# FFN of a Mamba block: gate and up over three PSUM banks, gate base a pass ahead, one side bank

## What was changed

Gate and up get three separate banks. 16 slots of a group (gate and up of 8 passes) rotate over them, the last slot apart; `gate_base`, `up_base`, `gate_diff` and `up_diff` replace two shared semaphores. TensorE's pass becomes: up base of f, gate base of f+1, side piece, gate differences, z matmuls of f-1, up differences, down projection of f-1, side piece. ScalarE takes the base silu of f+1 in pass f. On VectorE the low part of the sum moves from the start of the pass to behind the first product's low part. `side` becomes one bank, its pieces are spread over other q, and each now waits for the readers of the one before.

```diff
@@ -876,10 +876,10 @@
         rstd = sb("rstd", [P, TT])
         xr = staged(2, 2, [TT, DM], "p (a b) -> p a b")
 
-        gu_ps = ctx.enter_context(nc.psum_tensor("gu_ps", [P, 2, 512], F32))
+        gu_ps = [ctx.enter_context(nc.psum_tensor(f"gu_ps{i}", [P, 512], F32)) for i in range(3)]
         z_ps = ctx.enter_context(nc.psum_tensor("z_ps", [P, 2, 512], F32))
         o_ps = ctx.enter_context(nc.psum_tensor("o_ps", [P, 2, 512], F32))
-        side = ctx.enter_context(nc.psum_tensor("f_side", [P, 2, 512], F32))
+        side = ctx.enter_context(nc.psum_tensor("f_side", [P, 512], F32))
 
...
+        BANK = (0, 1, 2, 0, 1, 2, 0, 1, 2, 0, 1, 2, 0, 1, 2, 1)
+
+        def gate_bank(f):
+
+            return gu_ps[BANK[2 * f]]
+
+        def up_bank(f):
+
+            return gu_ps[BANK[2 * f + 1]]
+
+        def bank_free(m, f, t):
+
+            slot = 2 * f + t
+            older = [i for i in range(slot) if BANK[i] == BANK[slot]]
+            back = 0 if older else 1
+            last = older[-1] if older else max(i for i in range(2 * FC) if BANK[i] == BANK[slot])
+            return (silu_ready, a_ready)[last % 2], 2 * (FC * (m - back) + last // 2) + 2
+
         PIECES = 2 * FC
+        FLIP, FLIP_LOW = (0, 1), (1, 2)
+        LOGITS, HX, HX_LOW = 4, (6, 8), (7, 9)
+        SELECT, PICK, RW = 11, (12, 14), (13, 15)
+        NORM, NORM_OUT = 13, 6
...
+            def silu_of(f, at, k):
+                act.wait_ge((gate_base, gate_diff)[k], at + 1)
+                if begun(2 * at + k - 1):
+                    act.wait_ge(a_ready, 2 * at + k - 1)
+                nc.scalar.activation(silu[:, k], gate_bank(f)[:, :], ACT.Silu).then_inc(silu_ready, 1)
+
+            def high_of_a(at, k):
+                act.wait_ge(a_ready, 2 * at + k + 1)
+                if begun(at):
+                    act.wait_ge(z_done, at)
+                nc.scalar.activation(a_parts[:, k, 0], a[:, k], ACT.Copy).then_inc(ah_ready, 1)
+
             def main(m, par, edge):
                 act_on, tail_on, prep_on, norm_on = on(edge)
                 for f in range(FC):
                     at = FC * m + f
                     if f > 0 and act_on or f == 0 and tail_on:
                         high_of_sum(at - 1)
-                    for k in range(2):
-                        if act_on:
-                            act.wait_ge((base_done, diff_done)[k], at + 1)
-                            if begun(2 * at + k - 1):
-                                act.wait_ge(a_ready, 2 * at + k - 1)
-                            nc.scalar.activation(silu[:, k], gu_ps[:, 0], ACT.Silu).then_inc(silu_ready, 1)
-                            act.wait_ge(a_ready, 2 * at + k + 1)
-                            if begun(at):
-                                act.wait_ge(z_done, at)
-                            nc.scalar.activation(a_parts[:, k, 0], a[:, k], ACT.Copy).then_inc(ah_ready, 1)
-                        if k == 1 and act_on and f in (1, 2):
+                    if act_on:
+                        high_of_a(at, 0)
+                    if tail_on:
+                        tail(m - 1, 2 * f)
+                    if act_on:
+                        silu_of(f, at, 1)
+                    if f < FC - 1 and act_on:
+                        silu_of(f + 1, at + 1, 0)
+                    if f == FC - 1 and prep_on:
+                        silu_of(0, at + 1, 0)
+                    if prep_on:
+                        prep(m + 1, 1 - par, 2 * f)
+                    if act_on:
+                        high_of_a(at, 1)
+                        if f in (1, 2):
                             if begun(3 * m):
                                 act.wait_ge(zm_step, 3 * m)
                             act.wait_ge(mask_done, 2 * m + f)
-                            nc.scalar.activation(z_mask[:, f - 1], side[:, 1], ACT.Copy).then_inc(mask_ready, 1)
-                        if f == 2 and k == 1:
-                            nc.scalar.preload_act_table_set("natural_log_exp_and_others")
-                        if tail_on:
-                            tail(m - 1, 2 * f + k)
-                        if prep_on:
-                            prep(m + 1, 1 - par, 2 * f + k)
-                        if norm_on:
-                            norm(m + 2, 2 * f + k)
+                            nc.scalar.activation(z_mask[:, f - 1], side[:, :], ACT.Copy).then_inc(mask_ready, 1)
+                    if f == 2:
+                        nc.scalar.preload_act_table_set("natural_log_exp_and_others")
+                    if tail_on:
+                        tail(m - 1, 2 * f + 1)
+                    if prep_on:
+                        prep(m + 1, 1 - par, 2 * f + 1)
+                    if norm_on:
+                        norm(m + 2, 2 * f + 1)
 
             nc.scalar.preload_act_table_set("natural_log_exp_and_others")
             for q in range(PIECES):
@@ -1099,6 +1140,7 @@
                 prep(0, 0, q)
             for q in range(PIECES):
                 norm(1, q)
+            silu_of(0, 0, 0)
             over_groups(main)(act)
...
-                if q in (13, 14, 15):
+                if q in PICK:
 
                     if begun(FC * (s - 1)):
-                        dve.wait_ge(diff_done, FC * (s - 1))
-                    k = 0 if q == 13 else 1
+                        dve.wait_ge(up_diff, FC * (s - 1))
+                    k = PICK.index(q)
                     dve.wait_ge(pick_done, 2 * s + k + 1)
-                    for part in ((0, 1), (0,), (1,))[q - 13]:
+                    for part in range(2):
                         for t in range(2):
                             dve.wait_ge(hxl_ready, 2 * s + t + 1)
-                            nc.vector.tensor_tensor(hm[:, par, part, k, t], side[:, 0], hx[:, part, t].bitcast(F32),
+                            nc.vector.tensor_tensor(hm[:, par, part, k, t], side[:, :], hx[:, part, t].bitcast(F32),
                                                     ALU.mult).then_inc(hm_ready, 1)
 
             def norm(s, q):
@@ -1205,7 +1247,7 @@
...
                 for f in range(FC):
                     at = FC * m + f
-                    if f > 0 and act_on or f == 0 and tail_on:
-                        low_of_sum(at - 1)
                     for k in range(2):
                         if act_on:
-                            dve.wait_ge(silu_ready, 2 * at + k + 1)
+                            dve.wait_ge(silu_ready, 2 * at + (2 if k else 1))
+                            dve.wait_ge((up_base, up_diff)[k], at + 1)
                             if begun(at):
                                 dve.wait_ge(aw_step, 3 * at)
                                 dve.wait_ge(al_ready, 2 * at)
-                            nc.vector.tensor_tensor(a[:, k], silu[:, k], gu_ps[:, 1], ALU.mult).then_inc(a_ready, 1)
+                            nc.vector.tensor_tensor(a[:, k], silu[:, k], up_bank(f)[:, :], ALU.mult).then_inc(a_ready, 1)
                             dve.wait_ge(ah_ready, 2 * at + k + 1)
                             if begun(at):
                                 dve.wait_ge(z_done, at)
                             nc.vector.tensor_tensor(a_parts[:, k, 1], a[:, k], a_parts[:, k, 0].bitcast(F32),
                                                     ALU.subtract).then_inc(al_ready, 1)
+                        if k == 0 and (f > 0 and act_on or f == 0 and tail_on):
+                            low_of_sum(at - 1)
                         if tail_on:
                             tail(m - 1, 2 * f + k)
                         if prep_on:
@@ -1292,56 +1335,87 @@
                 return last
 
...
-                    k = q - 13
+                if q in PICK:
+                    k = PICK.index(q)
                     if k == 0:
                         pe.wait_ge(select_l, s + 1)
                     else:
-                        pe.wait_ge(hm_ready, 8 * s + 4)
-
-                    mm(side[:, 0], expand[:, k], select_t[:, 0], True, True).then_inc(pick_done, 1)
-                    if k == 1:
                         pe.wait_ge(rw_ready, 2 * s + 1)
-                    elif begun(2 * s):
-                        pe.wait_ge(mask_ready, 2 * s)
+                    mm(side[:, :], expand[:, k], select_t[:, 0], True, True).then_inc(pick_done, 1)
+                if q in RW:
+                    k = RW.index(q)
+                    pe.wait_ge(hm_ready, 8 * s + 4 * (k + 1))
                     for part in range(2):
-                        last = mm(side[:, 1], half[:, k], select_t[:, part], part == 0, part == 1)
+                        last = mm(side[:, :], half[:, k], select_t[:, part], part == 0, part == 1)
                     last.then_inc(rw_done, 1)
+
+            def base(m, par, f, t):
+
+                cols = slice(f * P, (f + 1) * P)
+                if f == 0 and t == 0:
+                    pe.wait_ge(xh_ready, 2 * MC * (m + 1))
+                    pe.wait_ge(xl_ready, MC * (m + 1))
+                    pe.wait_ge(hm_ready, 8 * m + 4)
```

(153 more changed lines are left out.)

## The program it belongs to

```python
    def _L0_ffn_ref(hidden_states, gate_w, w_gate, w_up, w_down, A1, B1, A3, B3, A2, B2):
        import jax, jax.numpy as jnp
        import numpy as np
        E = 8
        TOPK = 2
        SCALE = 2.0
        B, S, D = hidden_states.shape
        x = hidden_states.reshape(-1, D)
        N = x.shape[0]
        probs = jax.nn.softmax(x @ gate_w.T, axis=-1)
        vals, idx = jax.lax.top_k(probs, TOPK)
        rw = vals / jnp.sum(vals, axis=-1, keepdims=True)
        weight = jnp.zeros((N, E), x.dtype).at[jnp.arange(N)[:, None], idx].add(rw)
        common_w1 = x @ w_gate.T
        common_w3 = x @ w_up.T
        d1 = jnp.einsum('enr,efr->enf', jnp.einsum('nd,erd->enr', x, A1), B1) * SCALE
        d3 = jnp.einsum('enr,efr->enf', jnp.einsum('nd,erd->enr', x, A3), B3) * SCALE
        act = jax.nn.silu(common_w1[None] + d1) * (common_w3[None] + d3)
        out = jnp.einsum('ne,enf->nf', weight, act) @ w_down.T
        z = jnp.einsum('enf,erf->enr', act, A2)
        out = out + jnp.einsum('ne,enr,edr->nd', weight, z, B2) * SCALE
        return out.reshape(B, S, D)
    x = L0_attn_x            # (16, 512, 256) float32
...
    x = x + _layernorm(_L0_ffn_ref(_layernorm(x, axis=-1), L0_ffn_gate_w, L0_ffn_w_gate, L0_ffn_w_up, L0_ffn_w_down, L0_ffn_A1, L0_ffn_B1, L0_ffn_A3, L0_ffn_B3, L0_ffn_A2, L0_ffn_B2), axis=-1)
    return x
```

## The kernel as it stood

| | before |
|---|---|
| time, median of 3 | 3602.21 us (3600.44 to 3608.99) |
| span of the profiled execution | 3602.6 us |
| TensorE busy over the span | 3017.0 us (84%) |
| VectorE busy over the span | 2974.4 us (83%) |
| first gate matmul of the FFN starts | 2209.12 us |
| 2450 to 2600 us: TensorE busy, granted clock | 143.32 of 150 us, 0.98 |
| 3045 to 3060 us: TensorE busy, granted clock | 12.05 of 15 us, 0.77 |

### Profiler output for the unedited kernel

One profiled execution on the slowest core, in us unless ns is written; L12 is line 12 of the kernel. 1 busy time (PEld: TensorE's weight loads), 2 busy tenths in 40 slices (PEclk: granted clock), 3 DMA queues, 4 the chain that ended last, 5 costly groups with the idle time before them and its releaser, 6 DMA issues. The chain is left out here.

```text
span 3602.6 us, 55412 instructions
## 1 busy us (share of the span) xinstructions
PE 3017.0 (84%) x16928; PEld 2375.1 (66%) x16928; DVE 2974.4 (83%) x4312; ACT 1774.1 (49%) x2862; POOL 1607.6 (45%) x1717
## 2 busy tenths in 40 slices
PE   5877887887787788788788656999999999999998
PEld 3565666666665666566666544777777777777776
DVE  2999999999999999999999975666666666666665
ACT  5655655655565565565566424433343333333343
POOL 2554464455355345445545421444344444344444
PEclk8999999999999999999999886999999999999999
DMA  1000000000000000000000010000000000000000
GB/s 39 13 1 18 7 13 19 7 18 14 16 9 13 18 7 13 18 8 13 18 1 13 12 73 20 12 19 18 24 18 19 18 19 18 19 18 19 24 12 18
DMA packets 53522, 61.30 MB, mean 17 GB/s; under 512 B 2592, under 2 KB 52000, under 8 KB 52704
## 3 DMA queue, kind: packets, MB, share of 16 engines
q1 hardware_dynamic: 53216, 57.41, 5.0%
HBM read 40.62 MB, written 16.78 MB: 16 GB/s over the span
## 5 line engine op out<-in xcount | busy, mean ns | idle before, releaser
L547 DVE TENSOR_TENSOR_SCAN stage<-stage,bx_ps 128x512 f32<-128x512 f32 x1024 | 1234.2, 1205 | 33.8 <-PE bx_ps L590 31.9
L304 POOL TENSOR_SCALAR stage<-u_t,bc 128x512 f32<-128x512 f32 x1024 | 694.3, 699 | 1007.0 <-PE bx_ps L590 736.6
L590 PE MATMUL ht_ps<-ident,stage 128*128 128x128 f32 x4096 | 663.1, 287 | 331.9 <-DVE stage L547 250.4
L436 ACT ACTIVATE stage<-delta,a_neg 128x512 f32<-128x512 f32 x1024 | 679.0, 716 | 211.2 <-DVE stage L547 201.8
L590 PEld LDWEIGHTS ht_ps<-ident,stage 128*128 128x128 f32 x4096 | 490.5, 147 | 409.0 <-DVE stage L547 385.2
L994 POOL TENSOR_TENSOR stage<-stage 128x512 f32<-128x512 f32 x256 | 330.8, 1292 | 839.2 <-DVE stage L1258 839.2
L590 PEld LDWEIGHTS bx_ps<-ident,stage 128*128 128x128 f32 x4096 | 514.5, 148 | 284.3 <-issue 234.0
L590 PE MATMUL bx_ps<-ident,stage 128*128 128x128 f32 x4096 | 656.9, 285 | 47.4 <-POOL stage L304 47.4
L533 DVE SCALAR_TENSOR_TENSOR y_acc<-ht_ps,bc,y_acc 128x512 f32<-128x512 f32 x960 | 693.7, 723 | 0.9 <-PE ht_ps L590 0.8
L1262 DVE TENSOR_TENSOR f_a_parts<-stage,f_a_parts 128x512 fp32r<-128x512 f32 x256 | 291.6, 1139 | 223.2 <-ACT f_a_parts L1080 223.2
L1080 ACT ACTIVATE f_a_parts<-stage 128x512 fp32r<-128x512 f32 x256 | 161.8, 632 | 384.0 <-DVE stage L1258 291.5
(11 more groups left out here) (153 smaller groups left out, 4069.0 us busy)
## 6 DMA issues: line engine op xcount, KB each, us to landing
stage<-x_between SPq DMA_DIRECT2D x32, 512.0 KB, 4.3
xs<-in_x SPq DMA_DIRECT2D x16, 512.0 KB, 3.9
xr<-in_x SPq DMA_DIRECT2D x16, 512.0 KB, 4.8
x_between<-x SPq DMA_DIRECT2D x16, 512.0 KB, 3.2
out<-stage SPq DMA_DIRECT2D x16, 512.0 KB, 2.9
w_in<-in_w_in SPq DMA_DIRECT2D x1, 1024.0 KB, 6.0
stage<-in_w_gate SPq DMA_DIRECT2D x1, 1024.0 KB, 5.2
stage<-in_w_up SPq DMA_DIRECT2D x1, 1024.0 KB, 7.2
```

Of the source, the lines that this page charges most:

```text
L304: nc.gpsimd.tensor_scalar(v[:, n % 2, j], u_t[:, par, j], bc[:, par, j, n:n + 1], 1.0, ALU.mult, ALU.mult).then_inc(v_ready, 1)
L436: nc.scalar.activation(da[:, n % 2, i], delta[:, par, i], ACT.Exp, scale=a_neg[:, i, n:n + 1])\
L547: nc.vector.tensor_tensor_scan(h[:, n % 2, i], da[:, n % 2, i], bx_ps[i][:, :], 0.0, ALU.mult, ALU.add).then_inc(scan_done, 1)
L590: last = nc.tensor.transpose(out[:, i * P:(i + 1) * P], b, ident[:, :])
```

## Measured

Run time went up by 6.5%.

The changed kernel takes 3836.96 us (3835.86 to 3841.21) against 3601.32 us (3599.19 to 3608.99): ratio 1.0655, 95% interval 1.064 to 1.067, slower by 236 us. Mamba is as before; the first gate matmul of the FFN starts at 2208.53 us, and from there the FFN takes 1626 us in place of 1393.

What follows compares the result with a forecast made beforehand. TensorE was taken to set the pace in the FFN loop. The sum: 3602 - 75 (old waits) - 20 (clock) + 192 (down projection) + 20 (overlap) + 24 (masked products) = 3743 us; predicted 3740, range 3680 to 3820 us.

Steps and rivals of the forecast that it cites:

- the down projection would wait in each pass: FFN loop, TensorE: 1.4 to 1.9 us idle in each of 128 passes; at 1.5 us, 192 us.
- The forecast chain: From z's end to the down projection: copy, low part, low part of the sum; 2.1 to 2.6 us, 0.7 covered.
- The masked products: Four masked products of 2.47 us before the next single-bank matmul, twice a group: 1.5 us per group, 24 us.
- The clock (20 us back): In the FFN the granted clock, 0.97 there, can give back some 20 us more.
- the new banks remove nearly all old waits, 75 us: FFN, TensorE: gate base and silu a pass ahead and 2 us more slack remove nearly all 75 us of waits.
- the 20 us of lost overlap: FFN, TensorE: about 0.16 us of overlap lost in each of 128 passes, 20 us.
- the main wait: FFN, TensorE: the down projection's wait for the low part of the sum, 192 us over 128 passes.

## Looking back

### Why the direction was right and the size was not

**The main cause.** 3743 us was forecast and 3837 measured: slower, as said, but 236 us slower and not 141. TensorE's z matmuls (the low-rank part of the down product) read the parts of the products of the pass before, and these parts have one buffer. The change put the gate base of the next pass ahead of z, and the gate differences too. The first product, meanwhile, is ready sooner, since its silu was taken a pass ahead. So z, which before ended 0.2 us before VectorE had finished the first product (median over the passes; z's end is modelled), now ends 3.3 us after it. Until then ScalarE's copy, VectorE's low part and everything queued behind them stand still: ScalarE's wait for z rose from 73 us (from 2500 us on) to 405 us. With z alone moved ahead of the gate base, the side piece and the gate differences the kernel took 3581.3 us (0.9952 of before) in place of 3837.0; with z left where the change had put it and a second buffer for the first product's parts it took 3561.0 us (0.9895). The same buffer given to the kernel before made 0.9976. So the blocked buffer is the cause of all of the slowdown, and the rest of the change is worth about 0.8% once it is gone (0.9895 over 0.9976).

**That the down projection would wait in each pass: right.** The forecast chain (z ends, copy, low part, low part of the sum, 2.1 to 2.6 us, of which the up differences cover 0.7) was measured at 2.11 us with 1.42 us idle. Over the whole FFN it is 178 us of waits, against 192 forecast.

**The masked products: right.** They were to stand before the next matmul on the single side bank, twice a group, for 24 us in all. TensorE waited for them twice a group, 0.7 us each, 24 us over the FFN.

**The clock (20 us back): right in size.** TensorE stood at the lower of its two clock levels, half of the upper one, for 66 us of the FFN in place of 107, so at most about 20 us came back; that is an estimate from these two times.

**The step that failed most: that the new banks remove nearly all old waits, 75 us.** TensorE was idle for 80 us in the FFN before. The waits of those kinds still come to about 56 us: 23 us for the present product (47 before), 26 us at the return to the loop's head (6 before), and 8 us in gaps too small for a row (8 before). So 24 us went in place of 75. The gain was booked as if the slack were there, while the same forecast showed a chain that takes the slack away: with two buffers, where VectorE is not held up, its waits for the present product are gone from the list.

The return to the loop's head is a matter of its own. It now has two gaps at each of five returns, with TensorE at the lower clock level behind them: from 3010 to 3025 us the granted clock was 0.66, and six gate matmuls took 2.69 us in place of 1.56. With 128 increments without effect placed ahead of the loop, in the kernel with two buffers, the gaps were gone and the time fell by 22 us. So this cost comes of where the code lies, and not of what the loop does.

**What the sum left out or had too small.** The chain was followed to one matmul only. VectorE works in order, so what started 3 us late pushed back its side work too: the second low rank product on the single side bank waited 2.3 us for VectorE once a group, 33 us in all. And the 20 us of lost overlap were too few: TensorE was busy 16 us longer than before although the clock gave up to 20 back, which leaves up to 36 us for it, an estimate. With two buffers and the same mean clock it was busy 38 us less. Together, 51 us of old waits that stayed, 33 us of low rank product, 16 us of overlap and 6 us of smaller waits, less 14 us by which the main wait was put too high, make 92 of the 94 us by which the time lay above 3743.

**Which part was named as the cause.** The forecast put the cost down to the low part of the sum moving behind the low part of the product. With that undone alone the kernel took 3743.8 us: 93 of 236 us came back, because z still held the buffer and the waits moved to the masked products (1.8 us each, from 0.7), to the present product (29.1 us from 19.5) and to the copy that clears the output's bank (13.8 us). TensorE also stood at the lower clock level for 145 us of the FFN, in place of 66 in the changed kernel. It fell there around its longer waits, as 2.32 us at 3043 and 1.79 us at 3058; in the changed kernel the ten stretches at the lower level lie at the loop's head, at waits of 2.3 us and at the end, and none at the even 1.4 us waits of the down projection. Moving the low part of the sum alone in the kernel before cost 130 us in one run, so the order is harmful where the low part of the product comes late, and nearly harmless where it comes early (15.0 us of waits with two buffers).

**Left open.** How much of z's delay comes of the gate base and how much of the gate differences and the side piece was not separated. Nor was the idle time from late side work divided between the late VectorE and the single side bank; with two buffers the waits on that bank are gone but for 12 of 0.3 us, so by itself it costs TensorE next to nothing. Which of the remaining parts of the change brings the 0.8% was not tried either.

### What to carry to other kernels

When work is moved ahead of an instruction on a busy engine, look not at what that instruction computes but at which buffer it releases: z adds into a bank that nobody reads before the end of its group, yet its place held two other engines. Before booking a gain from slack, follow every wait of the in-order engine that is delayed, side work too, and not only the chain that ends at one matmul. A wait that vanishes in one experiment is only explained when the time comes back with it; here 147 us of waits vanished and 93 us came.

### What the runs showed of the hardware

Where a loop's head lies in the code is worth 22 us over five returns here: 128 increments without effect ahead of it removed the two gaps at each return (2.3 and 2.6 us at the one near 3050 us), and 40 packets of one instruction queue (164 to 124). The Trainium skill, Runtime: NRT & Kernel Launch, section Instruction fetch mechanics, says that a taken branch whose target is not in the window forces a fetch before execution goes on; by that rule the gaps are such fetches, and the trace agrees, since gaps and packets went together; that this queue serves TensorE is not shown. The section speaks of a window of two pages for engines in general and of a larger memory for TensorE; that the whole loop stays in it when it lies well is my reading, and no run here varied the loop's length.

Instructions of VectorE on 4 elements per partition took up to 2.12 us, in the changed kernel (and 2.0 us on average in the kernel before):

```profile
3088.48 2.40 POOL L1025 TENSOR_TENSOR stage<-stage 128x1024 f32<-128x1024 f32 x1
...
3088.57 0.18 DVE L1193 RECIPROCAL f_top_inv<-f_top_sum 128x4 f32<-128x4 f32 x1
3088.78 2.12 DVE L1195 TENSOR_TENSOR f_rw<-f_top,f_top_inv 128x4 f32<-128x4 f32 x1
```

The second one has two inputs in SBUF and ends at 3090.90, when GpSimd's addition ends (3090.88); the reciprocal with one input ran through in 0.18 us. The Trainium skill, SBUF — State Buffer, section Who interferes with whom, says that a VectorE instruction with two SBUF inputs contends with a GpSimd instruction that reads SBUF; the trace agrees.
